# Attention's output product by seven half products instead of eight, with f32 partial tiles

### What is the reference?

```
xn = layernorm(x)                                   # x: 4 x 2048 tokens x 2048
q, k, v = xn@Wq.T+bq, xn@Wk.T+bk, xn@Wv.T+bv        # rotated, turned into sin/cos features
out = mix of v over the heads of one token          # 2048 wide
s = out @ Wo.T + bo                                 # the product that is changed
g = silu(fwht(silu(xn@W1.T) * (xn@W3.T)) @ W2.T)    # feed-forward, 8192 wide
x = x + s * g
```

### What does the change do?

Rows (tokens) and columns of the output product are each cut into two halves, as is the inner dimension. For each column block cb (0 and 1: the left and the right 512 columns of both column halves) seven products are made in place of eight, each of four tiles of 128 tokens (tt) and 8 matmuls for a tile: 2 x 7 x 4 x 8 = 448 matmuls in place of 512. A12B21 adds on to A11B11 in its bank, S3T3 and A22T4 on to S2T2, S4B22 on to S1T1.

DVE makes eight row sums (`row_sum`, 128x2048 bf16; SW1, SW2, SW4, one in place in MIXT) and 16 weight sums (`wo_weight_sum`, 128x2048 bf16; TW1, TW2, two in place in W). ACT copies each A11B11 tile to an f32 tile X1 before A12B21 may go on (`keep_first`). DVE adds X1 to S2T2 and S3T3 into f32 tiles X2 and X3 (`keep_sum`); POOL adds the bias to X2, X3 and X1 (`add_bias`, 24 times 128x512 f32). The 32 finished tiles are each one DVE addition, as before (`wo_output`), into eight places STG in place of four, and are stored in another order. WO's loads come in another order, in pairs and with other waits; some of POOL's loads now stand behind its additions. `x_sum` and `quad_sums` are put elsewhere in DVE's order; the first two `keep_sums` are issued by SP one behind the other, after the 16th store.

```diff
-EARLY_SUMS = {9: 0, 14: 1, 24: 2}
+EARLY_SUMS = {16: (0, 1), 20: (2,), 26: (3,)}
...
+WO_STEPS = ((A11B11, A12B21, S2T2, S3T3, S1T1, S4B22, A22T4),
+            (A11B11, S2T2, A12B21, S3T3, A22T4, S1T1, S4B22))
+WO_ENDS = {A12B21: (0, 0), S1T1: (1, 1), S4B22: (0, 1), A22T4: (1, 0)}
+WO_SLOTS = (0, 1, 2, 3, 4, 5, 6, 7, 0, 1, 4, 5, 6, 7, 2, 3)
+WO_TILES = ((0, 0), (0, 1), (0, 2), (0, 3), (2, 0), (2, 1), (2, 2), (2, 3),
+            (1, 0), (1, 1), (3, 0), (3, 1), (3, 2), (3, 3), (1, 2), (1, 3))
...
-    d_s = [sem(f"d_s{i}") for i in range(4)]
+    d_s = [sem(f"d_s{i}") for i in range(8)]
...
+    WO_RAW = {(0, A11B11): N_WO, (0, A12B21): N_WO + 2, (0, S3T3): N_WO + 4, (0, S4B22): N_WO + 6,
+              (1, A11B11): N_WO + 8, (1, S3T3): N_WO + 10, (1, S4B22): N_WO + 12, (1, A12B21): N_WO + 14}
+    WO_BIAS = [(0, k, tt) for k in (2, 3, 1) for tt in range(4)] + [(1, 2, tt) for tt in range(4)]
+    WO_BIAS += [(1, 1, tt) for tt in range(4)] + [(1, 3, tt) for tt in range(4)]
+    WO_KEPT = {1: X1, 2: X2, 3: X3}
...
+    def wo_bank(cb, p, tt):
+
+        first = (2, 3, 0, 1) if (p in (A11B11, A12B21, S1T1, S4B22)) == (cb == 0) else (4, 5, 6, 7)
+        return first[tt]
...
-        for q in range(NWO):
-            dc, r = divmod(q, 8)
-            if q in EARLY_SUMS:
-                keep_sums(EARLY_SUMS[q])
+        for q, (cb, p, tt) in enumerate(WO_OUT):
+            half, side = WO_ENDS[p]
+            for kp in EARLY_SUMS.get(q, ()):
+                keep_sums(kp)
             sp.wait_ge(s_we, q + 1)
-            sp.dma_start(bass.AP(SD, r * 128 * DM + dc * 512, [[DM, 128], [1, 512]]),
-                         STG[q % 4][:, :]).then_inc(d_s[q % 4], 16)
-        keep_sums(NEARLY - 1)
-
-        for i in range(4):
-            sp.wait_ge(d_s[i], 16 * (NWO // 4))
+            sp.dma_start(bass.AP(SD, (half * 4 + tt) * 128 * DM + (side * 2 + cb) * 512, [[DM, 128], [1, 512]]),
+                         STG[q % 8][:, :]).then_inc(d_s[q % 8], 16)
+
+        for i in range(8):
+            sp.wait_ge(d_s[i], 16 * (NWO // 8))
...
-        for n in range(N_WO + 8, N_UP + 6):
-            g.wait_ge(s_wo, 8 * ((n - 8 - N_WO) // 4 + 1))
+
+        def add_bias(cb, k, tt):
+            dc = cb if k == 1 else cb + 2
+            if k == 1:
+                g.wait_ge(s_wx, wo_kept(cb, 3, tt))
+            else:
+                g.wait_ge(s_wx, wo_kept(cb, k, tt))
+            kept = WO_KEPT[k][tt][:, :]
+            g.tensor_tensor(kept, kept, BOB[:, dc * 512:dc * 512 + 512], op=ALU.add).then_inc(s_wb, 1)
+
+        def give_up(cb, p):
+            g.wait_ge(s_wp, WO_MADE[cb, p, 3])
+
+        g.wait_ge(d_bo, 16)
+        give_up(0, A11B11)
+        g.wait_ge(s_wt, wo_sum(0, 1, 1))
+        load(N_WO + 8)
+        load(N_WO + 9)
+        for tt in range(4):
+            add_bias(0, 2, tt)
+        give_up(0, S3T3)
+        load(N_WO + 10)
+        load(N_WO + 11)
+        for k in (3, 1):
+            for tt in range(4):
+                add_bias(0, k, tt)
+        give_up(0, S4B22)
+        load(N_WO + 12)
+        load(N_WO + 13)
+        give_up(0, A22T4)
+        load(N_WO + 14)
+        load(N_WO + 15)
+        give_up(1, A11B11)
+        g.wait_ge(s_wt, wo_sum(1, 1, 1))
+        load(N_UP)
+        load(N_UP + 1)
+        load_quads(2)
+        for tt in range(4):
+            add_bias(1, 2, tt)
+        load_quads(3)
+        for k in (1, 3):
+            for tt in range(4):
+                add_bias(1, k, tt)
+        give_up(1, A22T4)
+        for n in range(N_UP + 2, N_UP + 6):
             load(n)
-            if n in (N_WO + 11, N_WO + 15):
-                load_quads((n - N_WO - 3) // 4)
         g.wait_ge(s_sx, 1)
-        for i in range(4):
-            g.wait_ge(d_s[i], 16 * (NWO // 4))
+        for i in range(8):
+            g.wait_ge(d_s[i], 16 * (NWO // 8))
...
+        def wo_ready(cb, p, tt):
+
+            if p == A11B11:
+                if cb == 1:
+                    t.wait_ge(s_we, wo_out(0, A22T4, tt))
+                elif tt < 2:
+                    t.wait_ge(s_va, NV - 1 + tt)
+                else:
+                    t.wait_ge(s_am, NPAIR)
+            elif p == A12B21:
+                t.wait_ge(s_w1, 4 * cb + tt + 1)
+            elif p == S2T2:
+                if cb == 1:
+                    t.wait_ge(s_we, wo_out(0, S4B22, tt))
+                elif tt == 0:
+                    t.wait_ge(s_am, NPAIR)
+                    t.wait_ge(s_me, NPAIR)
+                t.wait_ge(s_ws, 4)
+                t.wait_ge(s_wt, wo_sum(cb, 2, 1))
+            elif p == S3T3:
+                t.wait_ge(s_wx, wo_kept(cb, 2, tt))
+                t.wait_ge(s_ws, 6)
+                t.wait_ge(s_wt, wo_sum(cb, 3, 1))
+            elif p == A22T4:
+                t.wait_ge(s_wx, wo_kept(cb, 3, tt))
+                t.wait_ge(s_wt, wo_sum(cb, 4, 1))
+            elif p == S1T1:
+                t.wait_ge(s_we, wo_out(cb, A12B21, tt))
+            else:
+                t.wait_ge(s_we, wo_out(cb, S1T1, tt))
+                t.wait_ge(s_ws, 8)
...
+        A, B = A11B11, A12B21
+        BESIDE = [[[(A, 0, range(0, 4))], [(A, 0, range(4, 7))], [(A, 0, range(7, 8)), (A, 1, range(0, 1))],
+                   [(A, 1, range(1, 2))]],
+                  [[(A, 1, range(2, 6))], [(A, 1, range(6, 8))], [(B, 0, range(0, 3))], [(B, 0, range(3, 4))]],
+                  [[(B, 1, range(0, 4))], [(B, 0, range(4, 6))], [(B, 1, range(4, 6))],
+                   [(A, 2, range(0, 8)), (A, 3, range(0, 8))]]]
...
-        for q in range(3):
-            attend_out(q, range(14, 16))
-        for q in range(3, 8):
-            attend_out(q, range(16))
-        for q in range(8, NWO):
-            dc, r = divmod(q, 8)
-            t.wait_ge(s_we, q - 7)
-            for m in range(16):
-                n = N_WO + dc * 4 + m // 4
-                if r == 0 and m % 4 == 0:
-                    t.wait_ge(*w_landed(n))
-                ins = t.matmul(P[WB[r]][:, :],
-                               MIXT[:, m * 1024 + r * 128:m * 1024 + r * 128 + 128],
-                               wslot(n, (m % 4) * 512, 512), start=(m == 0), stop=(m == 15))
-            ins.then_inc(s_wo, 1)
+        for tt in range(2):
+            wo_product(0, B, tt, range(6, 8))
+        for tt in range(2, 4):
+            wo_product(0, B, tt, range(8))
+        for cb in range(2):
+            for p in WO_STEPS[cb]:
+                if cb == 1 or p not in (A, B):
+                    for tt in range(4):
+                        wo_product(cb, p, tt, range(8))
...
+        def keep_first(cb, tt):
+            a.wait_ge(s_wp, WO_MADE[cb, A11B11, tt])
+            if cb == 1:
+                a.wait_ge(s_we, wo_out(0, A22T4, tt))
+            a.copy(X1[tt][:, :], P[wo_bank(cb, A11B11, tt)][:, :]).then_inc(s_w1, 1)
...
+        def row_sum(k, i):
+
+            quarter = {1: (1, 1), 2: (0, 0), 4: (0, 1), 3: (0, 0)}[k]
+            at = i * 2048
+            kept = {j: free(SW[j], at, (512, 4), (1, 512), row=4096) for j in SW}
+            if k == 1:
+                v.wait_ge(s_me, 24 + 8 * i)
+                out, one, two, op = kept[1], mix_quarter(1, 0, i), mix_quarter(1, 1, i), ALU.add
+            elif k == 2:
+                v.wait_ge(s_ws, 1 + i)
+                out, one, two, op = kept[2], kept[1], mix_quarter(0, 0, i), ALU.subtract
+            elif k == 3:
+                v.wait_ge(s_ws, 1 + i)
+                out, one, two, op = mix_quarter(1, 0, i), mix_quarter(0, 0, i), mix_quarter(1, 0, i), ALU.subtract
+            else:
+                v.wait_ge(s_ws, 3 + i)
+                out, one, two, op = kept[4], mix_quarter(0, 1, i), kept[2], ALU.subtract
+            v.tensor_tensor(out, one, two, op=op).then_inc(s_ws, 1)
+
+        def wo_weight_sum(cb, k, i):
+
+            b11, b21, b12, b22 = (W[:, slot * 2048 + i * 2048:slot * 2048 + i * 2048 + 2048] for slot in (0, 2, 4, 6))
+            t1, t2 = (TW[j][:, i * 2048:i * 2048 + 2048] for j in (1, 2))
+            if k == 1:
+                v.wait_ge(*w_landed(WO_RAW[cb, A11B11] + i))
+                v.wait_ge(*w_landed(WO_RAW[cb, S3T3] + i))
+                if cb == 1:
+                    v.wait_ge(s_wp, WO_MADE[0, S1T1, 3])
+                out, one, two = t1, b12, b11
+            elif k == 2:
+                v.wait_ge(*w_landed(WO_RAW[cb, S4B22] + i))
+                v.wait_ge(s_wt, wo_sum(cb, 1, i))
+                if cb == 1:
+                    v.wait_ge(s_we, wo_out(0, S1T1, 3))
+                out, one, two = t2, b22, t1
+            elif k == 3:
+                v.wait_ge(s_wt, wo_sum(cb, 1, i))
+                out, one, two = b12, b22, b12
+            else:
+                v.wait_ge(*w_landed(WO_RAW[cb, A12B21] + i))
+                v.wait_ge(s_wp, WO_MADE[cb, A12B21, 3])
+                v.wait_ge(s_wt, wo_sum(cb, 2, i))
+                out, one, two = b21, b21, t2
+            v.tensor_tensor(out, one, two, op=ALU.subtract).then_inc(s_wt, 1)
...
+        def keep_sum(cb, k, tt):
+
```

(93 more changed lines are left out.)

125 lines of the change are left out of this document (76 added, 49 removed).

### What did one profiled run look like?

One profiled execution on the slowest core, in us unless ns is written; L12 is line 12 of the kernel. 1 busy time (PEld: TensorE's weight loads), 2 busy tenths in 40 slices (PEclk: granted clock), 3 DMA queues, 4 the chain that ended last, 5 costly groups with the idle time before them and its releaser, 6 DMA issues.

```text
span 1638.6 us, 24251 instructions; the slowest of 8 cores (1623.2 to 1638.6 us)
## 1 busy us (share of the span) xinstructions
PE 1582.1 (97%) x7422; PEld 733.0 (45%) x7568; DVE 992.2 (61%) x1644; ACT 476.3 (29%) x779; POOL 204.5 (12%) x374
## 2 busy tenths in 40 slices
PE   4999999899999999999999999999999999999998
PEld 2444444544444444444444444444444444444443
DVE  4567796642446766777658778786666970251322
ACT  2667673400033333333333333333331100100111
POOL 3111110010011111011011001000111212211110
PEclk9999999999999999999999999999999999999999
DMA  9888868399999999999999998987959999979994
GB/s 219 180 149 159 190 144 165 73 165 176 193 150 171 173 171 165 173 160 174 171 162 168 182 188 145 170 159 155 161 122 272 210 167 161 148 200 265 269 293 137
DMA packets 117292, 289.02 MB, mean 176 GB/s; under 512 B 19968, under 2 KB 34304, under 8 KB 111024
## 3 DMA queue, kind: packets, MB, share of 16 engines
q0 software_dynamic: 54816, 192.44, 67.7%
q1 hardware_dynamic: 57744, 93.98, 21.2%
q10 hardware_dynamic: 4608, 1.05, 0.3%
HBM read 386.15 MB, written 51.74 MB: 267 GB/s over the span
## 4 chain that ended last, share of the span: by engine, by line
PE 77%; DMA 13%; DVE 4%; issue 2%; SPq 2%; ACT 1%; DVEq 0%; POOL 0%; ACTq 0%; POOLq 0%
PE p L953 47%; PE p L975 19%; DMA SD<-STG 6%; PE p L764 5%; DMA BC<-RD 2%; PE p L916 2%; PE p L780 2%; DMA OUT<-XR 1%; DMA RD<-NM 1%; DMA XR<-XFFN 1%; SPq L572 1%; DVE BN L1210 1%; DMA W<-WKQ 1%; DMA XT<-XATT 1%; DVE NM L1266 1%
## 5 line engine op out<-in xcount | busy, mean ns | idle before, releaser
L953 PE MATMUL p<-XNTF,W 128*128 128x512 bf16 x2007 | 464.8, 379 | 2.2
L975 PE MATMUL p<-W,DT 128*128 128x512 bf16 x1757 | 386.5, 379 | 3.3 <-DVE XB L1472 1.3
L953 PEld LDWEIGHTS p<-XNTF,W 128*128 128x128 bf16 x2048 | 200.4, 98 | 241.6
L975 PEld LDWEIGHTS p<-W,DT 128*128 128x128 bf16 x1792 | 175.2, 98 | 214.1 <-issue 3.7
L953 PE MATMUL p<-XS,W 128*128 128x512 bf16 x1003 | 234.8, 379 | 1.1
L764 PE MATMUL p<-XNTA,W 128*128 128x512 bf16 x768 | 173.6, 379 | 3.7 <-DMA W<-WKQ 2.1
L654 POOL DMA_DIRECT2D W<-W x128 | 67.6, 529 | 698.9 <-PE p L953 606.0
L953 PEld LDWEIGHTS p<-XS,W 128*128 128x128 bf16 x1024 | 100.3, 98 | 121.1 <-issue 0.5
L1403 DVE TENSOR_TENSOR SNX<-SNX,p 128x512 f32<-128x512 f32 x64 | 44.0, 687 | 133.1 <-PE p L953 131.8
L1429 DVE TENSOR_TENSOR DT<-DT 128x1024 bf16<-128x1024 bf16 x160 | 110.2, 689 | 15.9 <-ACT DT L1125 6.5
L764 PEld LDWEIGHTS p<-XNTA,W 128*128 128x128 bf16 x768 | 74.2, 98 | 91.3 <-issue 5.2
(11 more groups left out here) (121 smaller groups left out, 1587.4 us busy)
## 6 DMA issues: line engine op xcount, KB each, us to landing
W<-W POOLq DMA_DIRECT2D x128, 512.0 KB, 8.6
W<-TD POOLq DMA_DIRECT2D x64, 512.0 KB, 9.5
PB<-W2U POOLq DMA_DIRECT2D x28, 1024.0 KB, 15.5
TD<-PB SPq DMA_DIRECT2D x28, 1024.0 KB, 17.6
W<-W2U POOLq DMA_DIRECT2D x48, 512.0 KB, 8.9
W<-WKQ POOLq DMA_DIRECT2D x24, 512.0 KB, 10.6
BC<-RD SPq DMA_DIRECT2D x48, 256.0 KB, 7.0
W<-WO POOLq DMA_DIRECT2D x16, 512.0 KB, 12.2
```

The lines of the kernel that those rows point to most:

```text
L953: ins = t.matmul(P[b][:, :], w, x_part(p, k), start=(k == 0 and p in (A11B11, S1T1)), stop=(k == 7), skip_group_check=True)
L975: return t.matmul(P[DB[b]][:, :], stationary(r, kp, b // 2), w, start=(kp == 0 and r in (P5, P1, P2)), stop=(kp == 31), skip_group_check=True)
```

### How long did it take before?

| | |
|---|---|
| runs shown: median, lowest | 1643.82 us, 1643.1 us |
| the profiled execution's own time | 1640.14 us |
| its span (slowest core, core 4) | 1638.6 us |
| PE busy | 1582.1 us, 97% of the span |
| DVE, ACT, POOL busy | 992.2, 476.3, 204.5 us |
| the stretch from the last pair work to the feed-forward's first product, core 4 | 331.7 to 436.1 us |

### What happened to the run time?

The kernel now needs 0.63% more time.

Before: 1643.82 us; after: 1651.29 us, the median of five runs each. Some of these runs were slowed by a lower granted clock on one die, and the ratio is that of the others alone: 1.0063 with a 95% interval of 1.0041 to 1.0085 (the two medians by themselves give 1.0045). So the change is slower by about half a per cent, within the 2% called no change. The forecast was 1646 (1634 to 1657), so the time lies in its range and on the side that it named. But where the sum gave the slowest core 2.8 us more, the profiles show 11.1 (1638.6 us on core 4 before, 1649.7 on core 6 after), so parts of the sum are far off.

What follows compares the result with a forecast made beforehand. PE's matmuls bound nearly everything, beside a chain of STG stores. Core 6: 1636.5 - 0.6 + 1.5 + 3 + 1 = 1641.4 us, 2.8 above the slowest before; 1643 against the profiled execution, forecast 1646 (1634 to 1657).

Steps and rivals of the forecast that it cites:

- the sum: All terms added per core: core 6 at 1641.4 us, core 4 at 1639.1; the slowest goes up from 1638.6.
- The saving: PE in the output product: 64 matmuls fewer are worth 13.8 us, 0.84% of the run.
- The first wait: PE at column block 0's S2T2 waits 11.6 us for SW2, behind late loads and DVE's sums; 1.6 us clock loss.
- the signs that the prediction had set for being wrong: N_WO+7 landing before 338, PE's wait at S2T2 under 5 us, or POOL's additions over 2 us each.
- The sums of block 1: Column block 1's weight sums, waiting for loads N_WO+12 to N_WO+15: 1.5 us allowed (0 to 5).
- GpSimd's additions: POOL's 24 bias additions at 1.2 us each: 1 us allowed for their delay (0 to 10).
- rival (b): POOL's additions and DVE's sums hold each other up at block 0's S1T1 and S4B22: 6 to 10 us, chance 0.15.
- Quads and stores: Near block 1's S1T1 and S4B22, quads 2 and 3 wait for stores of quad sums: 3 us (0 to 10).
- Eight places of STG take away the DVE chain: At output tile stores: 66 us of DVE waits go, and the late T2, worth 4.4 us on core 4.
- (c): Rival: quads and stores come later, delaying the last tiles, T1 and T2; some 10 us more, chance 0.1.
- the forecast itself: Whole run: saving eaten by the wait at S2T2 plus 0 to 8 us of small ones; 1640 to 1650, chance 0.53.
- these 3 us: Added to the whole run's 1643, since the two lowest runs stood 3.0 and 3.7 us above the profiled execution.

Runs made afterwards that it cites:

- all_four: Changed kernel with row sums first, x_sums moved, quad sums 2 and 3 late, quads loaded later, four GpSimd additions earlier; ratio 0.9968 to the kernel before.
- rows_first: Changed kernel with DVE's four row sums SW1 and SW2 ahead of column block 0's four weight sums; 1635.1 us, kernel before beside it 1633.4.
- no_bias: Changed kernel without GpSimd's 24 bias additions, its waits kept, output lacking the bias; 1645.2 us, kernel before beside it 1636.8.
- stores_late: Changed kernel with SyncE storing quad sums 2 and 3 behind the last of the 32 tiles; 1650.3 us, kernel before beside it 1640.3.

### Why was the prediction right, and where it was wrong?

- **The saving.** 13.8 us by 64 matmuls: right. A batch of 32 still takes 6.9 us, and all_four shows most of it arriving.
- **The first wait.** 11.6 us and 1.6 of clock forecast, 11.67 and 2.4 measured on core 6, ended by a row sum as described. Its cause is shown by rows_first. Other cores have 6.6 to 11.4. On four of them (6.6 to 8.5 us) the last load landed 11.0 to 12.9 us after issue, where the forecast took some 16 for all cores; it landed there before 338, one of the signs that the prediction had set for being wrong, though the waits stay over its 5 us. The clock loss was under-sized; at half clock (0.50, 1.2 GHz) PE ran for over 2 us behind the longer waits, as these stretches behind the wait at S4B22 of block 0 show (the granted clock is the third number from the end):

```profile
379.00:381.00 2.00, 2.00 (x6) 0.66 (x5) 2.00 (x3) 0.00 (x0) 0.00 (x0) 0.50 0.19 66
...
384.40:386.00 1.60, 1.60 (x10) 0.70 (x8) 1.60 (x3) 0.00 (x0) 1.03 (x2) 1.00 0.24 81
```

- **The sums of block 1.** 1.5 us allowed; at block 1's S2T2 nothing on core 6 and up to 1.9 elsewhere.
- **GpSimd's additions.** Price right: 1.12 us, with 1.2 taken. Effect wrong: 1 us allowed, and in six of eight cores 3.90 and 1.7 of clock. This was rival (b), which had 0.15: at the place it named, with 5.6 us for the 6 to 10 priced. The term of 1 us took the two engines as free of each other; before, GpSimd's only arithmetic was one column wide, so no row could price it. And it was one `x_sum` that was held for 7 us, not eight tiles put back by 1.2 us each. In cores 2 and 5 additions and sums took turns, and PE didn't wait; core 2:

```profile
355.20 13.87 POOL L778 TENSOR_TENSOR X<-X,BOB 128x512 f32<-128x512 f32 x8 [0.33 <-issue]
```

```profile
357.07 1.49 DVE L1508 TENSOR_TENSOR XS<-XNTF 128x2048 bf16<-128x2048 bf16 x1
...
359.08 1.57 DVE L1508 TENSOR_TENSOR XS<-XNTF 128x2048 bf16<-128x2048 bf16 x1
```

  The Trainium skill, SBUF — State Buffer, "Who interferes with whom", has a DVE instruction with two SBUF inputs contend with a GpSimd instruction that reads SBUF, and the order of issue decide who is blocked. The trace agrees that they contend (8.13 us for 1.22); here the sum was held for the rest of a series of eight additions, not for one of 1.12 us, and in cores 2 and 5 the two engines took turns.
- **Quads and stores.** 3 us forecast (0 to 10): stores expected at 411 and 421 landed at 416 and about 422, and quads 2, expected near 421, at 429.0; 4.73 us and 2.3 of clock. The chain (store, load, quad sum, tile) was right, the term less than half of what it had to be, and the sum that holds up the tiles is `quad_sums(2)`; `quad_sums(3)`, which the prediction named, ran without a wait at 437.94. On core 6 GpSimd's additions are in this term too: the first quad sum took 3.35 us for 0.68, and 3.2 to 4.4 in six cores. In no_bias it took 0.69 on core 6, but waited 11.8 us for quads 2, and the mean wait of PE stayed at 2.4; so how much of this wait is theirs is not shown.
- **The step that failed: "Eight places of STG take away the DVE chain ... That removes the late T2".** The first half holds, 66.2 us of waits became 10.3. But I asked only how many batches lie between tile q and tile q-8, and not what SyncE has queued between them: the store of quad sums 2 stands ahead of tile 20's, and those sums wait for a load that waits for a store. So the last four tiles wait, and with them T1 and T2: a wait at T2 of 2.4 to 8.3 us in all eight cores, where before three cores waited, for 0.4, 0.9 and 2.75 us. stores_late shows it. This "removal" was credited with 4.4 us on core 4, and the wait cost 2.6 and 1.4 on core 6.

So core 6 reads, against the forecast: first wait +0.9, block 1 -1.5, the hold +4.6, quads +4.0, T2 +2.6; 10.6 us more, of 11.5 that the stretch shows, and 1.4 of clock behind it. The span is only 8.3 us above the 1641.4 of the sum: 0.4 us were won ahead of the stretch and 2.8 behind it. The latter is no gain of the change: behind the stretch the cores differ from before by -4.9 to +7.6 us, by -0.1 as the mean, and the cause of that scatter stays open.

The mechanism that eats the gain was named. That the slowest core lost 11.1 us and not 2.8 comes from three terms: the hold and T2, set near zero, and the quads, set too low. That the time still lies in the range is in part luck. At 1651.3 it is above the 1640 to 1650 of the forecast itself, and the range holds it since rivals (b) and (c) were drawn into it. And the forecast added 3 us to the sum's 1643, as the runs of before stood so far above its profiled execution; those of after do not (1651.29 is both), so these 3 us cover part of an error of 8.

### What carries over to other kernels?

When work is moved off a full engine, follow every queue on which a wait now stands ahead of something else: here three of four losses were orders (row sums behind weight sums, a store behind another's wait, sums beside a series of additions), and with other orders PE lost less without any less work. A product saved on PE is worth its time only if its new operands are ready; price the landing of the last load plus all that stands behind it on its engine, before the saving.
